# Own order for the last unit and the end of the first attention

## The chip, the cores and the metric

The kernel runs on one core of a Trainium2 chip. The metric is the device time of one execution in microseconds (us); the median of several executions counts. A core has TensorE (PE, matrix products into PSUM banks), VectorE (DVE), ScalarE (ACT), GpSimd (POOL) and SyncE (SP, here the queue of the transfers). Each engine works through its own list of instructions in order, and the lists meet only at semaphores: an instruction waits until a counter has reached a value.

## The reference

Four layers, each added to its input: attention, feed-forward with low-rank terms, attention, feed-forward, each on the layer-normalized rows. The change lies in the first attention and in what it prepares for the first feed-forward.

```python
x = x + _L0_attn_ref(_layernorm(x, axis=-1), ...)   # the first attention
x = x + _L0_ffn_ref(_layernorm(x, axis=-1), ...)
...
def _L0_attn_ref(x, Wq, Wk, Wv, Wo):                # x: (2, 512, 512)
    N_HEADS, N_KV, HEAD_DIM = 32, 8, 16
    ...
    scores = jnp.einsum('bhqd,bhkd->bhqk', q, k_h) / math.sqrt(HEAD_DIM)
    scores = jnp.where(causal[None, None], jnp.finfo(scores.dtype).min, scores)
    attn = jax.nn.softmax(scores, axis=-1)
    ctx = jnp.einsum('bhqk,bhkd->bhqd', attn, v_h)
    ctx = ctx.transpose(0, 2, 1, 3).reshape(b, t, D_OUT)
    return ctx @ Wo
```

## The kernel before

The program has five blocks one after the other: projections of the first attention (`project0`), the first attention itself (`attend0`, from 58 to 314 us), the first feed-forward, the second attention, the second feed-forward. Fp32 values are carried as a high and a low part: an operand is rounded by ScalarE ("high"), the rest is made by VectorE or GpSimd ("low"), and a product of two such operands is three products on TensorE.

`attend0` works in units. A unit `u` is a pair of key heads of one batch; there are 8 (`NU`), the last is unit 7. A unit has four query tiles `i` of 128 tokens (`QT` = 4), each with the key tiles `j` up to `i` and the two key heads `x`. In a unit:

- `turn_keys`, `turn_queries(u, i, 0)`: TensorE transposes keys and queries; VectorE and ScalarE copy them into rows.
- `scores` (L1416, L1423) into one of three score banks, and `maxima` on VectorE (L244, L1651), which frees the bank. The negative maxima of a tile are put beside the queries by two small GpSimd operations (`put_maxima`, L1982 and L1984), and `turn_queries(u, i, 1)` transposes them together (semaphore `parted`).
- `turned_scores` (L1440, L1446 to L1448): scores again, with the keys along the partitions and the maxima taken off; `exponentials` (L1846) and `high` (L1856) on ScalarE; the low half on GpSimd (L2014), 20 a unit, in order.
- `weigh` (L1461 to L1473): the values times the exponentials into the context bank `a_cbank`; `read_heads` (L1683) on VectorE copies it, `turn_back` (L1484) transposes it into `a_hbank`, `take_heads` (L1693 to L1701, four operations) divides by the sums.

When all heads of a token tile `t` are there, `turn_tile` (L1494) transposes them, `tile_high` (L1886) and `low` (L1705) make the parts `a_c_hi` and `a_c_lo`, `project_tile` (L1504 to L1506) is the output projection of twelve products of 512 columns, and `add_tile` (L1709, L1711) adds it to `x` and takes statistics. Tiles 0 to 3 (batch 0) are projected in units 5 and 6, tiles QT to QT+3 (4 to 7, batch 1) after unit 7. In unit 7 and behind it stand also the normalization of tiles 0 to 3 for the feed-forward (`variances`, `roots` on ScalarE, `inverses`, then for each tile `make_row` L1717, `turn_rows` L1515, `high_row` L1863, `low_row` L1724), the first weights of the feed-forward (`gate_up_high` L1868, the low halves on GpSimd L2021), its low-rank operand (`low_rank_high` L1872 on ScalarE, `low_rank_low` L1731 on VectorE) and the sum over the four quarters of the rows (`fold_up` L2064, `fold_high`, `fold_low` L2077).

The order is written out by hand, in one loop over the units for each of TensorE, VectorE and ScalarE. The loop runs from -1 to NU, so that unit `u` overlaps the end of unit `u - 1`, with special cases for single units: `u == NU - 1` for the rows in unit 7 and `tail` (`u == NU`) for what follows it, where only the end of unit 7 and the tiles are left. In `project_tile`, ahead of the wait for `c_ready` of tile QT, stand six products that nobody reads (`keep_busy`, L237). GpSimd's loop over the low halves is not touched. Score banks are claimed in a fixed round (`claim_score`): each claim waits until the bank's third-last user has been read. The one bank `qkbank` serves all transposes of keys, queries and tiles (`claim_qkbank`).

The changed functions:

## Time and profile before

| | us |
| --- | --- |
| three timed runs: lowest, median, highest | 1351.69, 1351.95, 1353.35 |
| the profiled execution | 1350.05 |
| its span in the profile | 1348.2 |
| TensorE busy in the span | 1307.6 (97%) |
| VectorE, ScalarE, GpSimd busy | 1037.0, 706.7, 697.0 |
| granted TensorE clock, share of full | 0.999 |

The page is of one profiled execution. Busy time of TensorE is that of its products with modelled ends, and neighbouring products overlap in it, so start-to-start distances tell more than durations. In the timeline a row gives start, duration, engine, line, operation, tiles (out<-in) and, in brackets, the idle time ahead of it with what released it. Tile names leave the numbers of buffers out; `raw` in a row of GpSimd or VectorE may be the memory that queries or head copies use.

### The profile page before, as it was taken

What the parts mean: (1) busy time and instruction counts of PE and PEld (TensorE: products, weight loads), DVE (VectorE), ACT (ScalarE), POOL (GpSimd) and SP (SyncE); (2) the same over time, 40 slices, a digit from 0 to 9 for tenths busy, and PEclk for the clock granted to TensorE, in tenths of its full rate; (3) what the DMA queues carried; (4) which work ended last, traced back from release to release, by engine and by line L of the source; (5) the groups of instructions that cost most, each with busy time, mean ns of one, the idle gap of its engine ahead of it and who ended that gap; (6) DMA issues with size and microseconds to landing.
All of it is one profiled execution on the core that took longest, in us unless ns stands there. A gap on an engine that the chain in (4) does not pass through costs nothing. (4 is left out here: it accounts for less than half of the span.)

```text
span 1348.2 us, 20450 instructions
## 1 busy us (share of the span) xinstructions
PE 1307.6 (97%) x6779; PEld 1064.2 (79%) x6779; DVE 1037.0 (77%) x2432; ACT 706.7 (52%) x1550; POOL 697.0 (52%) x643
## 2 busy tenths in 40 slices
PE   7899999988998999999999999999999999899999
PEld 5667777756776888888888888888888888688877
DVE  7889898868588887787788777877877888775553
ACT  3488887775454454445545544554545455443433
POOL 5689997772545542543444334425424433266643
PEclk9999999999999999999999999999999999999999
DMA  4100000101102110110101101101101001111222
GB/s 148 33 10 5 9 5 6 36 17 56 40 1 78 33 47 11 38 32 17 41 23 32 40 9 32 46 10 38 34 16 32 24 18 31 37 45 56 64 69 84
DMA packets 61848, 47.23 MB, mean 35 GB/s; under 512 B 12912, under 2 KB 51184, under 8 KB 61488
## 3 DMA queue, kind: packets, MB, share of 16 engines
q1 hardware_dynamic: 61744, 45.92, 11.7%
q8 instruction: 55, 0.90, 0.3%
q14 instruction: 49, 0.40, 0.1%
HBM read 41.69 MB, written 2.10 MB: 32 GB/s over the span
## 5 line engine op out<-in xcount | busy, mean ns | idle before, releaser
L2014 POOL TENSOR_TENSOR a_p_lo<-a_prob,a_p_hi 128x512 fp32r<-128x512 f32 (+1 forms) x160 | 185.5, 1186 | 26.2 <-ACT a_p_hi L1856 25.3
L244 DVE CUSTOM_DVE_ANT_0 a_score<-a_score,mask_w 128x512 f32<-128x512 f32 (+3 forms) x344 | 174.4, 548 | 7.2 <-PE a_score L1416 4.6
L738 ACT ACTIVATE a_pt_hi<-a_ring 128x512 fp32r<-128x512 f32 x160 | 94.0, 597 | 162.8 <-PE a_ring L422 162.8
L896 POOL TENSOR_TENSOR a_rot_a<-a_rot_a,a_rot_b 128x512 f32<-128x512 f32 x79 | 102.6, 1298 | 146.0 <-DVE a_rot_b L600 146.0
L729 ACT ACTIVATE a_prob<-a_score,a_nmax 128x128 f32<-128x128 f32 (+3 forms) x256 | 132.2, 530 | 57.9 <-DVE a_nmax L244 57.8
L365 PE MATMUL a_xo<-h_hi,w_both 128*128 128x512 f32 x384 | 150.5, 392 | 1.9 <-DVE a_rot_b L600 1.5
L367 PE MATMUL a_xo<-h_hi,w_both 128*128 128x512 f32 x384 | 150.3, 391 | 0.0
L366 PE MATMUL a_xo<-h_lo,w_both 128*128 128x512 f32 x384 | 149.5, 389 | 0.0
L901 POOL TENSOR_TENSOR a_p_lo<-a_rot_a,a_p_hi 128x512 fp32r<-128x512 f32 x79 | 102.4, 1296 | 65.6 <-ACT a_p_hi L755 65.6
L580 DVE TENSOR_TENSOR a_pt_lo<-a_ring,a_pt_hi 128x512 fp32r<-128x512 f32 x160 | 108.6, 687 | 31.8 <-ACT a_pt_hi L738 30.8
L574 DVE TENSOR_SCALAR a_prob<-a_prob,a_rinv 128x128 f32<-128x128 f32 (+3 forms) x256 | 106.7, 459 | 4.8
L906 POOL TENSOR_TENSOR w_both<-raw,w_both 128x512 fp32r<-128x512 f32 x45 | 59.6, 1324 | 86.3 <-ACT w_both L766 86.3
L365 PE MATMUL a_xo<-a_wo_hi,a_c_hi 128*128 128x512 f32 x256 | 102.7, 401 | 1.4 <-DVE a_c_lo L585 1.4
L755 ACT ACTIVATE a_p_hi<-a_rot_a 128x512 fp32r<-128x512 f32 x79 | 49.7, 630 | 103.4 <-POOL a_rot_a L896 103.4
L911 POOL TENSOR_TENSOR a_wo_lo<-raw,a_wo_hi 128x512 fp32r<-128x512 f32 x32 | 42.5, 1340 | 116.5 <-ACT a_wo_hi L780 116.5
L1846 ACT ACTIVATE a_prob<-a_turned 128x512 f32<-128x512 f32 (+1 forms) x160 | 87.2, 550 | 26.8 <-POOL a_p_lo L2014 13.6
L367 PE MATMUL a_xo<-a_wo_hi,a_c_lo 128*128 128x512 f32 x256 | 100.4, 392 | 0.0
L366 PE MATMUL a_xo<-a_wo_lo,a_c_hi 128*128 128x512 f32 x256 | 100.0, 390 | 0.0
L422 PE MATMUL a_ring<-ident,a_prob 128*128 128x128 f32 x640 | 93.6, 272 | 0.7 <-DVE a_pt_lo L580 0.5
L1856 ACT ACTIVATE a_p_hi<-a_prob 128x512 fp32r<-128x512 f32 (+1 forms) x160 | 88.8, 584 | 6.8 <-PE a_cbank L1462 5.2
L422 PEld LDWEIGHTS a_ring<-ident,a_prob 128*128 128x128 f32 x640 | 77.8, 140 | 17.9 <-DVE a_pt_lo L580 0.7
L365 PE MATMUL a_score<-a_p_hi 128*128 128x128 f32 (+3 forms) x256 | 87.5, 342 | 2.9 <-ACT a_prob L729 2.0
(467 smaller groups left out, 3703.1 us busy)
## 6 DMA issues: line engine op xcount, KB each, us to landing
raw<-in_L_attn_wq SPq DMA_DIRECT2D x32, 256.0 KB, 2.9
raw<-in_L_attn_wo SPq DMA_DIRECT2D x32, 256.0 KB, 2.6
raw<-in_L_gate_up_t SPq DMA_DIRECT2D x20, 256.0 KB, 3.2
raw<-in_L_down_t SPq DMA_DIRECT2D x20, 256.0 KB, 2.8
raw<-in_L_attn_wk SPq DMA_DIRECT2D x8, 256.0 KB, 2.9
raw<-in_L_attn_wv SPq DMA_DIRECT2D x8, 256.0 KB, 2.9
out<-x SPq DMA_DIRECT2D x8, 256.0 KB, 2.4
x<-in_L_attn_x SPq DMA_DIRECT2D x3, 512.0 KB, 7.8
```

Source lines behind the costliest of these rows:

```text
L244: return nc.vector.tensor_tensor_reduce(scores, scores, m.mask_w[:, T - n:T], -1.0, LARGE, ALU.add, ALU.min, to)
L365: nc.tensor.matmul(out, l_hi, r_hi, start=start, stop=False)
L366: nc.tensor.matmul(out, l_hi, r_lo, start=False, stop=False)
L367: return nc.tensor.matmul(out, l_lo, r_hi, start=False, stop=stop)
L422: last = nc.tensor.transpose(ring[n % 2][:, h * P:(h + 1) * P], prob[i % 2][:, h, j * P:(j + 1) * P], m.ident[:, :])
L574: last = nc.vector.tensor_scalar(pr, pr, rinv[:, i % 2, h:h + 1], None, ALU.mult)
L580: nc.vector.tensor_tensor(pt_lo[:, n % NPT, :], ring[n % 2][:, :], pt_hi[:, n % NPT, :].bitcast(F32), ALU.subtract).then_inc(ring_read, 1)
L729: nc.scalar.activation(prob[i % 2][:, h, 0:n], score[e % NS][:, (h % per) * n:(h % per + 1) * n], ACT.Exp, bias=nmax[:, i % 2, h:h + 1], s ...
L738: nc.scalar.activation(pt_hi[:, n % NPT, :], ring[n % 2][:, :], ACT.Copy).then_inc(pt_hi_done, 1)
L896: nc.gpsimd.tensor_tensor(of_a, of_a, of_b, ALU.add).then_inc(summed, 1)
L901: nc.gpsimd.tensor_tensor(p_lo[:, u % 2, c, :], products(u, c)[0], p_hi[:, u % 2, c, :].bitcast(F32), ALU.subtract).then_inc(p_ready, 1)
L2014: nc.gpsimd.tensor_tensor(p_lo[:, mm % NP, 0:n], prob[:, mm % NE, 0:n], p_hi[:, mm % NP, 0:n].bitcast(F32), ALU.subtract).then_inc(p_ready, 1)
```

## The change

TensorE's, VectorE's and ScalarE's loops now end with unit 6 (`range(-1, NU - 1)`), their special cases for unit 7 and the tail are gone, and each list goes on with an order of its own for unit 7 and the end. All operations of the computation are the same; their order differs. `project_tile` is cut into two halves of six products each, which may stand apart, and the six idle products are gone. On VectorE the variances stand behind the second maximum of tile 1, the inverses and row 0 behind the seventh maximum of tile 2, row 1 and the low half of row 0 between the maxima of tile 3, rows 2 and 3 behind all maxima, and `take_heads(6, 3)` too; `low_rank_low` stands behind `take_heads(7, 1)`. On ScalarE the root is first, `low_rank_high` stands in query tile 2, and `gate_up_high(1)` at the end. GpSimd's and SyncE's lists are unchanged.

The diff, cut to its core (`last` is unit 7):

```diff
-            def project_tile(t):
-                out = claim_score()
-                if t == QT:
-                    keep_busy(nc, m.ident_b, out, 6)
-                pe.wait_ge(c_ready, t + 1)
-                for k in range(KT):
+            def project_tile(t, part):
+
+                if part is EARLY_K:
+                    projections[t] = claim_score()
+                    pe.wait_ge(c_ready, t + 1)
+                out = projections[t]
+                for k in part:
                     nc.tensor.matmul(out[:, :], c_hi[:, t % 2, k, :], wo_hi[:, k, :], start=(k == 0), stop=False)
...
-                high.then_inc(projected, 1)
-                last.then_inc(scored, 1)
+                if part is LATE_K:
+                    high.then_inc(projected, 1)
+                    last.then_inc(scored, 1)
...
-            for u in range(-1, NU + 1):
+            for u in range(-1, NU - 1):
...
+            scores(last, 3, 1, 3)
+            weigh(last, 1, 0, 1)
+            weigh(last, 1, 1, 1)
+            turn_rows(1)
+            turned_scores(last, 2, 0, 1)
+            turn_queries(last, 3, 1)
+            turn_back(last, 0)
...
+            turned_scores(last, 3, 1, 0)
+            project_tile(QT, EARLY_K)
+            turned_scores(last, 3, 0, 1)
+            weigh(last, 2, 1, 1)
+            turn_tile(QT + 1)
+            weigh(last, 2, 0, 2)
+            weigh(last, 2, 1, 2)
+            turned_scores(last, 3, 1, 1)
+            project_tile(QT, LATE_K)
...
+            weigh(last, 3, 0, 3)
+            weigh(last, 3, 1, 3)
+            project_tile(QT + 2, EARLY_K)
+            turn_back(last, 3)
+            project_tile(QT + 2, LATE_K)
             turn_tile(QT + 3)
             pe.wait_ge(score_read, turned_at[QT - 1][1])
             fold_up(nc, m, hbank, 0).then_inc(m.f_made, 1)
-            assert score[count["score"] % NS] is m.shared
-            project_tile(QT + 3)
+            project_tile(QT + 3, EARLY_K)
+            project_tile(QT + 3, LATE_K)
...
+            read_queries(last, 0)
+            maxima(last, 1, 0, 1)
+            dve.wait_ge(stats_made, QT)
+            next_ln.variances(dve)
...
+            maxima(last, 2, 1, 2)
+            next_ln.inverses(dve)
+            make_row(0)
+            maxima(last, 2, 1, 3)
...
+            maxima(last, 3, 1, 3)
+            take_heads(last - 1, 3)
+            read_heads(last, 1)
+            take_heads(last, 0)
+            read_queries(last, 3)
+            make_row(2)
+            low(QT)
+            make_row(3)
+            take_heads(last, 1)
+            low_rank_low()
+            low_row(1)
+            low_row(2)
+            read_heads(last, 2)
+            low(QT + 1)
+            take_heads(last, 2)
+            add_tile(QT)
...
+            next_ln.roots(act)
+            exponentials(last, 0, 0, 0)
+            read_queries(last, 3)
+            high(last - 1, 3, 1, 3)
```

Three places in the lists. VectorE at the first rows in unit 7; `n1a_row` is a normalized row, `n1a_y` and `n1a_rstd` the inverses, L244 the maxima (two rows each). Before:

```order
L244 ISA shared,a_nmax<-shared,mask_w 128x512
L244 ISA a_nmax 128x1
L244 ISA a_score,a_nmax<-a_score,mask_w 128x512
L244 ISA a_nmax 128x1
L110 RECIPROCAL n1a_y<-n1a_sd 128x4
L111 TENSOR_TENSOR n1a_y<-n1a_y 128x4
L112 TENSOR_TENSOR n1a_y<-n1a_y,n1a_ve 128x4
L113 TENSOR_SCALAR n1a_y<-n1a_y 128x4
L114 TENSOR_TENSOR n1a_rstd<-n1a_y 128x4
L1717 TENSOR_SCALAR n1a_row<-x,n1a_mv,n1a_rstd 128x512
L244 ISA a_score,a_nmax<-a_score,mask_w 128x512
L244 ISA a_nmax 128x1
```

Now:

```order
L244 ISA a_score,a_nmax<-a_score,mask_w 128x384
L244 ISA a_nmax 128x1
L110 RECIPROCAL n1a_y<-n1a_sd 128x4
L111 TENSOR_TENSOR n1a_y<-n1a_y 128x4
L112 TENSOR_TENSOR n1a_y<-n1a_y,n1a_ve 128x4
L113 TENSOR_SCALAR n1a_y<-n1a_y 128x4
L114 TENSOR_TENSOR n1a_rstd<-n1a_y 128x4
L1820 TENSOR_SCALAR n1a_row<-x,n1a_mv,n1a_rstd 128x512
L244 ISA a_score,a_nmax<-a_score,mask_w 128x384
L244 ISA a_nmax 128x1
L244 ISA shared,a_nmax<-shared,mask_w 128x512
L244 ISA a_nmax 128x1
```

The inverses and row 0 move ahead of three maxima: behind the seventh of tile 2 instead of the second of tile 3.

VectorE where the first tile of batch 1 is added (`x<-a_score,x`); `b_st` is the low-rank operand, `a_c_lo` the low half of tile QT+1. Before:

```order
L1701 TENSOR_TENSOR head<-a_head_sum,a_hbank 128x4x2x16
L1709 TENSOR_TENSOR x<-a_score,x 128x512
L1711 BN_STATS stats<-x 128x6
L1724 TENSOR_TENSOR h_lo<-a_score,h_hi 128x4x128
L1717 TENSOR_SCALAR n1a_row<-x,n1a_mv,n1a_rstd 128x512
L1705 TENSOR_TENSOR a_c_lo<-a_qkbank,a_c_hi 128x512
```

Now:

```order
L1804 TENSOR_TENSOR head<-a_head_sum,a_hbank 128x4x2x16
L1834 TENSOR_TENSOR b_st<-head,b_st 32x2048
L1827 TENSOR_TENSOR h_lo<-shared,h_hi 128x4x128
L1827 TENSOR_TENSOR h_lo<-a_score,h_hi 128x4x128
L1786 COPY raw<-a_cbank 66x512
L1808 TENSOR_TENSOR a_c_lo<-a_qkbank,a_c_hi 128x512
L1796 RECIPROCAL a_hbank<-a_hbank 128x8
L1797 COPY a_head_sum<-a_hbank 128x128
L1799 TENSOR_TENSOR a_head_sum<-a_hbank,a_head_sum 128x128
L1804 TENSOR_TENSOR head<-a_head_sum,a_hbank 128x4x2x16
L1812 TENSOR_TENSOR x<-a_score,x 128x512
L1814 BN_STATS stats<-x 128x6
```

The low half of tile QT+1 stands ahead of the addition of tile QT, and the low-rank operand, the last but one operation of the list before, stands here. Rows 2 and 3 have gone ahead of this place.

TensorE around the last `weigh` (the first row) and `turn_back` (`a_hbank<-ident,raw`). Before:

```order
L1473 MATMUL a_cbank<-a_p_lo,vw 66x4x64
L1484 MATMUL a_hbank<-ident,raw 128x66 x4
L1504 MATMUL a_score<-wo_hi,a_c_hi 128x512
L1505 MATMUL a_score<-wo_lo,a_c_hi 128x512
L1506 MATMUL a_score<-wo_hi,a_c_lo 128x512
```

Now:

```order
L1475 MATMUL a_cbank<-a_p_lo,vw 66x4x64
L1507 MATMUL a_score<-wo_hi,a_c_hi 128x512
L1508 MATMUL a_score<-wo_lo,a_c_hi 128x512
L1509 MATMUL a_score<-wo_hi,a_c_lo 128x512
L1507 MATMUL a_score<-wo_hi,a_c_hi 128x512
L1508 MATMUL a_score<-wo_lo,a_c_hi 128x512
L1509 MATMUL a_score<-wo_hi,a_c_lo 128x512
L1486 MATMUL a_hbank<-ident,raw 128x66 x4
L1507 MATMUL a_score<-wo_hi,a_c_hi 128x512
```

Half of the projection of tile QT+2 stands between the last `weigh` and `turn_back`, the other half behind it.

## Rows read from the trace of the kernel before

Columns of a windows row: the stretch and its length; busy us (and instructions) of PE, PEld (weight loads), DVE, ACT and POOL; granted clock, share of the DMA engines, GB/s.

**Rows 1.** Windows view: ordinary unit, last unit to its last transpose of queries, then the stage's end.

```profile
161.20:187.40 26.20, 25.62 (x163) 19.45 (x162) 23.83 (x66) 22.43 (x45) 24.45 (x29) 1.00 0.02 6
...
252.30:281.30 29.00, 25.64 (x155) 18.18 (x154) 26.49 (x74) 23.75 (x47) 22.93 (x28) 1.00 0.19 42
281.30:314.30 33.00, 29.52 (x157) 21.59 (x156) 18.91 (x35) 19.35 (x36) 19.19 (x16) 1.00 0.06 17
```

**Rows 2.** TensorE's timeline in the first stretch: start, us, operation, idle before and releaser.

```profile
268.24 0.50 PE L1416 MATMUL shared<-a_k_rows,a_q_rows 128*128 128x512 f32 x1 [0.76 <-DVE a_nmax L244]
...
277.27 0.50 PE L1416 MATMUL a_score<-a_k_rows,a_q_rows 128*128 128x512 f32 x1 [1.11 <-DVE a_nmax L244]
...
278.94 0.63 PE L1515 MATMUL shared<-ident,n1a_row 128*128 128x128 f32 x4 [0.70 <-DVE a_nmax L244]
```

**Rows 3.** TensorE's timeline in the second stretch: idle products and the wait.

```profile
289.23 1.47 PE L237 MATMUL a_score<-ident_b 128*128 128x512 bf16 x6
290.35 0.59 PE L1504 MATMUL a_score<-wo_hi,a_c_hi 128*128 128x512 f32 x1
...
299.46 0.47 PE L1504 MATMUL shared<-wo_hi,a_c_hi 128*128 128x512 f32 x1 [1.80 <-DVE a_c_lo L1705]
```

**Rows 4.** TensorE's timeline in the tail and at the next block.

```profile
305.79 0.46 PE L1484 MATMUL a_hbank<-ident,raw 66*128 66x66 f32 x4 [0.81 <-DVE raw L1683]
306.06 0.48 PE L1504 MATMUL a_score<-wo_hi,a_c_hi 128*128 128x512 f32 x1
...
308.94 0.60 PE L1494 MATMUL a_qkbank<-ident,head 128*128 128x128 f32 x4
...
311.29 0.47 PE L1504 MATMUL shared<-wo_hi,a_c_hi 128*128 128x512 f32 x1
...
314.65 0.47 PE L2519 MATMUL f_tbank<-h_hi,f_lo 128*128 128x512 f32 x1 [0.33 <-PEq L1283]
```

**Rows 5.** GpSimd's timeline around the last maxima.

```profile
280.71 0.20 POOL L1982 CAST raw<-a_nmax 128x8 fp32r<-128x8 f32 x1 [2.02 <-DVE a_nmax L244]
...
281.15 12.25 POOL L2014 TENSOR_TENSOR a_p_lo<-a_prob,a_p_hi 128x512 fp32r<-128x512 f32 x10
```

**Rows 6.** VectorE's timeline: variances, one `take_heads`, then the stage's end.

```profile
266.48 1.05 DVE L102 TENSOR_SCALAR n1a_ve<-n1a_mv 128x4 f32<-128x4 f32 x1
...
277.08 0.21 DVE L1693 RECIPROCAL a_hbank<-a_hbank 128x8 f32<-128x8 f32 x1
...
278.04 0.69 DVE L244 CUSTOM_DVE_ANT_0 shared<-shared,mask_w 128x512 f32<-128x512 f32 x1
...
295.62 0.69 DVE L1709 TENSOR_TENSOR x<-a_score,x 128x512 f32<-128x512 f32 x1
...
298.63 0.68 DVE L1705 TENSOR_TENSOR a_c_lo<-a_qkbank,a_c_hi 128x512 fp32r<-128x512 f32 x1
...
311.18 2.28 DVE L1731 TENSOR_TENSOR b_st<-head,b_st 32x2048 fp32r<-32x2048 f32 x1
```

**Rows 7.** Instances of three lines: count, duration in ns (minimum/median/maximum), first and last start.

```profile
L1717 DVE TENSOR_SCALAR n1a_row<-x,n1a_mv,n1a_rstd x4: 537/857/1206, 271.8 to 297.5; 128x512 f32<-128x512 f32 x4
...
L2374 DVE TENSOR_TENSOR f_p_lo<-f_prod,f_p_hi x24: 676/686/1655, 325.5 to 399.6; 128x512 fp32r<-128x512 f32 x24
...
L237 PE MATMUL p_qbank<-p_idle x12: 379/631/631, 1.0 to 5.2; 128*128 128x512 bf16 x12
```

**Rows 8.** ScalarE's timeline: the table loads.

```profile
267.79 1.28 ACT L164 ACT_TABLE_LOAD   x1
...
269.83 1.28 ACT L1846 ACT_TABLE_LOAD   x1
```

**Rows 9.** Groups of GpSimd from 280.6 to 303.1: busy, mean ns, idle before.

```profile
L2014 POOL TENSOR_TENSOR a_p_lo<-a_prob,a_p_hi 128x512 fp32r<-128x512 f32 (+1 forms) x14 | 16.8, 1235 | 3.8 <-ACT a_p_hi L1856 3.8
```

**Rows 10.** VectorE's timeline in the next block.

```profile
337.66 1.66 DVE L2374 TENSOR_TENSOR f_p_lo<-f_prod,f_p_hi 128x512 fp32r<-128x512 f32 x1 [1.14 <-ACT f_p_hi L2165]
```

**Rows 11.** GpSimd's timeline in the next block.

```profile
338.71 3.97 POOL L2301 TENSOR_TENSOR f_d_lo<-f_d_raw,f_d_hi 128x1536 fp32r<-128x1536 f32 x1
```

More of the change, by code:

```diff
@@ new lines, in _ @@
+            weigh(last, 0, 0, 0)
+            turned_scores(last, 1, 0, 1)
+            scores(last, 3, 0, 2)
+            scores(last, 3, 0, 3)
+            weigh(last, 0, 1, 0)
+            turned_scores(last, 1, 1, 1)
+            turned_scores(last, 2, 0, 0)
+            turn_back(last - 1, 3)
+            scores(last, 3, 1, 0)
+            scores(last, 3, 1, 1)
+            scores(last, 3, 1, 2)
+            turned_scores(last, 2, 1, 0)
+            weigh(last, 1, 0, 0)
+            weigh(last, 1, 1, 0)
@@ new lines, in _ @@
+            scores(last, 3, 1, 3)
[5 more added lines that the diff above has]
+            turn_back(last, 0)
+            turned_scores(last, 2, 1, 1)
+            turned_scores(last, 2, 0, 2)
+            weigh(last, 2, 0, 0)
+            turned_scores(last, 2, 1, 2)
+            turn_back(last, 1)
+            turn_tile(QT)
+            weigh(last, 2, 1, 0)
+            turn_rows(2)
@@ new lines, in _ @@
+            weigh(last, 2, 0, 1)
+            turned_scores(last, 3, 0, 0)
+            turned_scores(last, 3, 1, 0)
[7 more added lines that the diff above has]
+            project_tile(QT, LATE_K)
+            turned_scores(last, 3, 0, 2)
+            turned_scores(last, 3, 1, 2)
+            turn_rows(3)
@@ L1799, in _ @@
                 take_heads(u - 1, 3)
-                if tail:
-                    add_tile(QT + 2)
-                    low(QT + 3)
-                    low_rank_low()
-                    dve.wait_ge(m.f_hi_done, 1)
-                    fold_low(nc, m, hbank, 0).then_inc(m.f_ready, 1)
                 maxima(u, 3, 1, 1)
```

227 lines of the change are left out of this document (160 added, 67 removed).

## The prediction

> **What bounds the kernel now.** I read the windows view first, cut where the first attention's units begin. The reader is to see how full TensorE is in an ordinary unit and how much less in the last one. An ordinary unit takes 26.2 us, TensorE being busy for all but 0.6 us of it. The last unit and the end of the stage, from the turning of its keys at 252.3 us to the last output projection at 314.3 us, take 62.0 us: 29.0 us until the unit's last transpose of queries (281.3), then 33.0 us. TensorE's busy time is 3.4 and 3.5 us short of them [rows 1]. GpSimd is the other engine near its limit in an ordinary unit: it is busy 24.45 of 26.2 us [rows 1], making the low halves of the exponentials.
>
> Next I read TensorE's own timeline, for rows that carry an idle time. In the first stretch the largest waits are 0.76, 1.11 and 0.70 us, 2.6 us in all; each ends with a maximum of VectorE, so a score bank was still unread [rows 2]. In the second, one wait stands out, 1.80 us for `a_c_lo` of tile QT+1, and besides it stand six idle products, from 289.23 to the first product of the projection at 290.35, 1.1 us [rows 3]. In the tail, TensorE waits 0.81 us for VectorE's copy of the last context bank; then follow twelve products (306.06 to 308.94, so 2.9 us), four transposes and the fold of eight products (2.35 us from 308.94 to 311.29), and twelve products more. The next block's first product starts at 314.65 us [rows 4].
>
> After that block boundary the code is the same in both kernels. So what the stage saves should arrive at the end in full. I make the sum against the profiled execution: span 1348.2 us, time 1350.05 us. The median of the three timed runs is 1351.95 us, 1.9 us higher; I take the same saving off it.
>
> **Part 1, the last unit up to 281.3 us.** Four things move: the root (`roots`, which brings two table loads) from behind the unit's first exponential to ahead of it; the variances ahead of some maxima; the inverses and row 0 ahead of the last maximum of query tile 2; and `take_heads(6, 3)` behind the last four maxima. What ends the stretch is this chain: VectorE's last maximum of tile 3, then two small GpSimd operations from 280.71 on [rows 5], then the transpose. GpSimd's long burst of low halves, from 281.15 on [rows 5], stands behind the same two operations in its queue.
>
> VectorE is busy 26.49 us of the 29.0 [rows 1], so I count what stands ahead of the last maximum on it. `take_heads` costs 277.08 to 278.04, 1.0 us [rows 6], and now comes later: a gain of 1.0 us. The rows and statistics are the same operations as before; their price depends on when they meet GpSimd. `make_row` takes between 0.54 and 1.21 us [rows 7], and the `n1a_ve` operation, of four columns only, took 1.05 us [rows 6]. The inverses and row 0 now fall where GpSimd has less to do, which may give back 0.7 us (1.21 less 0.54) or cost as much where row 1 meets it. I take 0.3. Against it: the two table loads of 1.28 us each, 2.6 us together [rows 8], now delay the unit's first exponential itself, and so GpSimd's first low half. GpSimd had 2.02 us of idle time right ahead of the two small operations [rows 5], which covers most of that; without that cover it would be paid in full. Gain of part 1: 1.3 us, so the transpose starts at about 280.0. Bounds: no gain (the delay of the exponentials comes through) and 2.6 us (all three waits gone).
>
> **Part 2, from there to the last `weigh`.** Before, this takes from 281.3 to 304.8, 23.5 us. The six idle products go, 1.1 us, at no cost elsewhere, since nobody reads them. The wait of 1.80 us goes as well [rows 3]: `low(QT+1)` stood on VectorE behind `add_tile(QT)`, a low row and row 3, which took from 295.62 to 298.63 [rows 6]; now it stands ahead of `add_tile(QT)`. The projections are cut in halves of six products, 1.4 us each, with `weigh` and `turned_scores` between. What is late next? GpSimd. Its fourteen low halves take 16.8 us, with 3.8 us idle among them [rows 9]. From 280.0 the burst can end at 296.8 at the earliest, and with half a microsecond each for ScalarE's first operand and for the last products (one 0.6 us activation, four products) the last `weigh` can end at 297.8. TensorE's own list bounds it later: 23.5 us less 1.1, less 1.8, less 0.9 us for its other waits (the 3.5 us of [rows 1] less the 1.80 and 0.81 already named) and less half a microsecond for gaps that the modelled ends hide is 19.2 us, so 299.2. TensorE's list, not GpSimd, is the bound, by about 1.4 us.
>
> One moved step reaches for that slack: `low_rank_low` (2.28 us, both operands in SBUF) ran at 311.18, when GpSimd was through [rows 6]; now it stands in the middle of the burst, behind `take_heads(7, 1)`, and rows 2 and 3 just ahead of it. The nearest row for such a meeting: another VectorE operation with both operands in SBUF took 1.66 us [rows 10], where its kind's median is 0.69 [rows 7], and GpSimd's neighbour of 1536 columns took 3.97 us [rows 11], 0.1 us over three times the 1.29 us of a 512-column one (16.8 us over twelve full and two half ones [rows 9]). So VectorE waits about 1 us, and GpSimd loses between nothing and 2.28 us. At nothing the last `weigh` ends at 299.2; at 2.28 us and a wait of VectorE for each of the two rows, at 301.2 (297.8 plus 2.3 plus two times 0.54). I take 300.6, nearer the upper end: the step is three times as long as the one in [rows 10], and the exponentials behind it wait for GpSimd's results, so the loss is passed on. Part 2 then takes 20.6 us, a gain of 2.9 us (bounds 1.0, if only the idle products go, and 4.3).
>
> The Trainium skill, "SBUF — State Buffer", section "Who interferes with whom", says that a VectorE instruction with two SBUF inputs and a GpSimd instruction that reads SBUF exclude one another, and that the second to issue blocks until the first is done. The VectorE side agrees with [rows 10]; the GpSimd side of [rows 11] shows less than a full block. By the rule, GpSimd would lose the whole 2.28 us, and the last `weigh` would end at 301.2.
>
> **Part 3, the tail.** Behind the last `weigh` now stand six products (1.4 us) in place of a wait: they cover the copy of the context bank, whose wait was 0.81 us [rows 4]. The second six cover `take_heads` (1.0 us), and the fold (its share of the 2.35 us, about 2.0) covers ScalarE's and VectorE's halves of the last tile (0.6 and 0.7 us). Gain 0.9 us with the issue of the transposes; bounds 0.5 and 1.0. `low_rank_low` no longer stands ahead of `fold_low`, but TensorE reached the boundary no earlier than VectorE did, so that adds nothing.
>
> **The sum.** 1.3 + 2.9 + 0.9 = 5.1 us. Profiled execution: 1350.05 - 5.1 = 1344.95 us; median of the runs: 1351.95 - 5.1 = 1346.85 us.
>
> **The rivals.** (a) GpSimd and VectorE hardly disturb each other: part 2 gains 4.3, together 6.5 us, 1345.45 us. For it: the small loss in [rows 11]. With the upper bounds of all parts it is 7.9 us, 1344.05 us. (b) The exponentials pay for the root, and the burst for the moved steps: parts 0.3, 1.0 and 0.9, together 2.2 us, 1349.75 us. For it: VectorE keeps strict order, and each of its waits holds maxima or copies behind; against: the 2.02 us of idle time. (c) The change does less than it says: the idle products stood in a time in which TensorE would have waited for `a_c_lo` anyway, and the halves only move the 1.80 us. Then parts 1 and 3 remain, 2.2 us, the same time as (b). (d) Slower: the idle products kept TensorE's clock up. The granted clock is 1.00 in both stretches [rows 1], the upper level of 2.4 GHz, also over the wait of 1.80 us. At the lower level, 1.2 GHz, an idle product took 631 ns [rows 7], against 379 for the shortest of that row: 0.25 us more. Were the clock to fall in the tail, its 32 products would cost 8.0 us: 1351.95 - 5.1 + 8.0 = 1354.85 us. From 21 such products on it eats the whole gain. Against: the waits become shorter, and other products take the place of the idle ones.
>
> **How the numbers follow.** Chances: the forecast (gain 3.5 to 6 us) 0.50; (a) 0.24; (b) and (c) together 0.20; (d) 0.06. A measurement of this kernel can tell about 0.2%, 2.7 us, from no change. Of (b) and (c) a quarter lies beyond that, 0.05. Faster by more: 0.50 + 0.24 + 0.05 = 0.79; within: 0.15; slower: 0.06. The range of 8 in 10 runs from a gain of 7.7 us (nearly all of (a)) to one of 1.5 us (most of (b) and (c)): 1344.2 to 1350.5 us.
>
> **What the changed profile would show.** Part 1: the small GpSimd operations on the last maxima at 279.4 to 280.0 instead of 280.71. Part 2: no wait over 0.8 us ahead of a product of `a_c_hi`; `b_st` on VectorE inside GpSimd's burst, at 2.3 us if it waits for nothing and 3 us or more if it does; the last `weigh` near 300.6. Part 3: no wait at the last `turn_back`, the next block's first product near 309.5. Wrong it would be if GpSimd starves in the unit's first half, if `weigh` waits for low halves over 2 us in all, or if the granted clock falls.

## The result, and the profile after

The median is 1344.49 us (1343.57 to 1345.51, 4 runs) against 1351.82 us (4 runs) for the kernel before: ratio 0.9941, 95% interval 0.9929 to 0.9952. Times 1351.95 us that is 1343.97 us (1342.4 to 1345.5), where 1346.85 us was forecast: faster, as forecast, but by 8.0 us instead of 5.1, and 0.2 us under the low end of the range. The changed kernel run again (the experiment `c0`) gave 1343.91 us and a ratio of 0.9946 (0.9934 to 0.9957). Its profiled execution took 1345.09 us, span 1343.3 us.

Four landmarks on TensorE cut the stage: the turning of unit 7's keys, the last turning of queries, the last `weigh`, the next block's first product.

| us | before | after | gained | forecast |
|---|---|---|---|---|
| keys to last turning of queries | 29.00 | 27.02 | 2.0 | 1.3 |
| to last `weigh` | 23.43 | 20.12 | 3.3 | 2.9 |
| to next block's first product | 9.96 | 8.77 | 1.2 | 0.9 |
| stage | 62.39 | 55.91 | 6.5 | 5.1 |
| behind the stage, to the end of the span | 1033.55 | 1035.35 | -1.8 | 0 |

(The keys are turned at 252.26 us before and at 252.04 after.) So there are two things to explain: 1.4 us more in the stage than forecast, and what happened outside it. Windows view of the kernel after, the stretches of [rows 1] (columns as there):

```profile
161.20:187.40 26.20, 25.62 (x165) 19.47 (x163) 23.84 (x66) 22.45 (x46) 24.46 (x29) 1.00 0.03 6
252.10:279.10 27.00, 26.01 (x156) 18.69 (x154) 24.94 (x72) 24.74 (x46) 22.70 (x27) 1.00 0.20 46
279.10:307.60 28.50, 27.34 (x149) 20.86 (x149) 19.58 (x38) 18.20 (x36) 21.37 (x16) 1.00 0.07 19
```

TensorE is 1.0 and 1.2 us short of being always busy, where it was 3.4 and 3.5 short. VectorE's busy time in the first stretch fell from 26.49 to 24.94 us, part of it because two operations left the stretch. TensorE's timeline, the rows that stand against [rows 2 to 4]:

```profile
262.31 0.45 PE L1418 MATMUL a_score<-a_k_rows,a_q_rows 128*128 128x384 f32 x1 [0.27 <-DVE a_nmax L1754]
...
270.76 0.33 PE L1474 MATMUL a_cbank<-a_p_hi,vw 128*66 128x256 f32 x1 [0.32 <-POOL a_p_lo L2179]
...
288.82 0.34 PE L1474 MATMUL a_cbank<-a_p_hi,vw 128*66 128x256 f32 x1 [1.09 <-POOL a_p_lo L2179]
...
299.30 0.39 PE L1507 MATMUL a_score<-wo_hi,a_c_hi 128*128 128x512 f32 x1
...
300.70 0.41 PE L1486 MATMUL a_hbank<-ident,raw 66*128 66x66 f32 x4
...
307.95 0.47 PE L2684 MATMUL f_tbank<-h_hi,f_lo 128*128 128x512 f32 x1 [0.33 <-PEq L1284]
```

All waits of [rows 2], the 1.80 us of [rows 3] and the 0.81 us of [rows 4] are gone. One new wait came, 1.09 us for a low half of GpSimd. The last `weigh` is followed at once by half a projection, and `turn_back` waits for nothing. GpSimd's and VectorE's timelines show where the 1.09 us is from:

```profile
278.52 0.20 POOL L2147 CAST raw<-a_nmax 128x8 fp32r<-128x8 f32 x1 [0.80 <-DVE a_nmax L244]
```

```profile
285.86 2.32 DVE L1834 TENSOR_TENSOR b_st<-head,b_st 32x2048 fp32r<-32x2048 f32 x1
```

```profile
286.18 2.58 POOL L2179 TENSOR_TENSOR a_p_lo<-a_prob,a_p_hi 128x256 fp32r<-128x256 f32 x1
```

and so do GpSimd's groups from 279.3 to 300 us (busy, mean ns | idle before):

```profile
L2179 POOL TENSOR_TENSOR a_p_lo<-a_prob,a_p_hi 128x512 fp32r<-128x512 f32 x12 | 15.6, 1325 | 0.6 <-ACT a_p_hi L1986 0.4
L2179 POOL TENSOR_TENSOR a_p_lo<-a_prob,a_p_hi 128x256 fp32r<-128x256 f32 x2 | 3.3, 1670 | 0.1
```

The two half-width low halves took 3.3 us together, so the other one took 0.76 us. The one that met `low_rank_low` started 0.32 us behind it, took 2.58 us and ended 0.6 us behind its end. VectorE did not wait (2.32 us, against 2.28 in [rows 6]); GpSimd did.

Why VectorE was quicker in the first stretch is seen by its timeline, before:

```profile
270.58 0.62 DVE L111 TENSOR_TENSOR n1a_y<-n1a_y 128x4 f32<-128x4 f32 x1
...
274.75 1.21 DVE L1717 TENSOR_SCALAR n1a_row<-x,n1a_mv,n1a_rstd 128x512 f32<-128x512 f32 x1
```

and after, with all instances of `make_row` behind:

```profile
268.10 0.16 DVE L111 TENSOR_TENSOR n1a_y<-n1a_y 128x4 f32<-128x4 f32 x1
...
272.82 0.55 DVE L1820 TENSOR_SCALAR n1a_row<-x,n1a_mv,n1a_rstd 128x512 f32<-128x512 f32 x1
```

```profile
L1820 DVE TENSOR_SCALAR n1a_row<-x,n1a_mv,n1a_rstd x4: 545/592/1116, 268.9 to 283.8; 128x512 f32<-128x512 f32 x4
```

Rows 0 and 1 took 0.55 and 1.21 us before and 0.55 us each after; the L111 operation took 0.62 us before and 0.16 after. That is 1.1 us less on VectorE, and `take_heads` is 0.9 us more (run `e7` below): together the 2.0 us of part 1. The 1.1 us is read from the two timelines; no run isolates it.

Behind the stage the code is the same, yet 1.8 us were lost there in this execution. The windows behind the stage, after:

```profile
315.00:317.00 2.00, 0.26 (x2) 0.13 (x2) 1.80 (x8) 0.95 (x3) 0.24 (x1) 1.00 0.25 94
317.00:319.00 2.00, 2.00 (x7) 1.57 (x8) 0.98 (x3) 0.48 (x1) 0.00 (x0) 0.56 0.00 0
319.00:321.00 2.00, 2.00 (x7) 1.33 (x6) 1.04 (x2) 1.09 (x2) 1.48 (x1) 0.58 0.00 0
321.00:323.00 2.00, 2.00 (x12) 1.68 (x11) 1.31 (x3) 1.12 (x2) 1.09 (x2) 1.00 0.00 0
```

The granted clock fell to its lower level, 1.2 GHz, for about 3.4 us, right behind a wait of 1.74 us for VectorE's first product of the feed-forward (the product that ends it starts at 316.87). The wait is there before as well (1.72 us), without the fall. The fall is not all of the 1.8 us. Against the run `c0` below, which has no fall there, VectorE's operations, counted from the block boundary, are 1.1 us late behind the fall, still 1.0 us late up to 830 us behind the boundary, and 1.7 us from then on, where the clock stays at 1.00. At that place one of the two operations of a row took 1.1 us longer (the first two rows: after and `c0`; the third: GpSimd's operation beside them, after):

```profile
1137.97 1.87 DVE L574 TENSOR_SCALAR a_prob<-a_prob,a_rinv 128x384 f32<-128x384 f32 x2
...
1137.54 0.75 DVE L574 TENSOR_SCALAR a_prob<-a_prob,a_rinv 128x384 f32<-128x384 f32 x2
...
1138.33 1.29 POOL L934 TENSOR_TENSOR w_both<-raw,w_both 128x512 fp32r<-128x512 f32 x1 [2.03 <-ACT w_both L772]
```

Were these the change's doing, or chance? And the medians differ by 7.3 us, more than the stage gained, though this execution's span is only 4.9 us shorter. The first experiments ask that.

### The profile page after: what moved, and what is told of

Its sections match the earlier page's. It is cut to its first block and busy times, and to the rows that moved or that the text cites. A ratio compares the mean times of both kernels' runs of the same rounds, so it can differ in the third digit from the quotient of the medians.

```text
span 1343.3 us, 20439 instructions
## 1 busy us (share of the span) xinstructions
PE 1308.2 (97%) x6773; PEld 1065.4 (79%) x6773; DVE 1037.2 (77%) x2432; ACT 706.3 (53%) x1550; POOL 698.3 (52%) x643
## 5 line engine op out<-in xcount | busy, mean ns | idle before, releaser
L244 DVE CUSTOM_DVE_ANT_0 a_score<-a_score,mask_w 128x512 f32<-128x512 f32 (+3 forms) x344 | 174.5, 549 | 6.7 <-PE a_score L1418 4.1
```

The source lines that it names most:

```text
L244: return nc.vector.tensor_tensor_reduce(scores, scores, m.mask_w[:, T - n:T], -1.0, LARGE, ALU.add, ALU.min, to)
```

## The experiments

The stage's parts come from each run's trace at the four landmarks; three profiled executions with the changed lists gave 55.91, 55.89 and 55.93 us, so one execution without a fall of the clock in the stage settles tenths of a microsecond there. A run without a ratio was executed once, and only its stage is read.

**The changed kernel again, and each half of the change alone.** The edit of the next two: the change's explicit lists up to a cut and the lists of before behind it, or the other way round, both without idle products.

> The changed kernel again, beside the next three. In its profiled execution the stage from the turning of the last unit's keys to the next block's first product took 55.9 us where the kernel before took 62.4, so 6.5 us less, but the span shrank by only 4.9 us: the granted clock was down to 0.5 for about 3.4 us in the feed-forward that follows, near 317 to 320 us. Theory A (the dip comes in most executions of both kernels, and the profiled execution of the kernel before happened to be without it): the stage again takes 55.9 us, the median is 6.5 to 7.5 us under that of the kernel before, and the dip is there again. Rival B (the dip belongs to the change, because the idle products or the phase are gone): the dip is there in every execution and the kernel before never has it; then the median is about 4.9 us lower.

> The change's lists up to the last turning of queries (TensorE), the last reading of the turned queries (VectorE) and the low half of the 2,1,1 exponentials' operand (ScalarE); behind these the lists of the kernel before, with whole projections, but without the six idle products. Theory A (the parts add up: 2.0 us to the last turning of queries, 3.3 us to the last weighing, 1.2 us behind it, of which the idle products are 1.1): the last turning of queries starts near 279.1 us, 27.0 us behind the turning of the keys, and the stage takes 62.4 - 2.0 - 1.1 = 59.3 us. Rival B (GpSimd's burst sets what follows, so an earlier start of it is given back in waits of the old order): the turning of queries as early, but the stage takes over 60.5 us.

> The lists of the kernel before up to the same points, and behind them those of the change (rows made behind the maxima, halves, no idle products). Theory A (the parts add up): the last turning of queries stays near 29.0 us behind the turning of the keys; the last weighing and the tail gain 4.5 us, so the stage takes 57.9 us. Rival B (most of the gain of the later part is only possible because of the free room that the first part makes): the stage takes over 59 us, with waits ahead of the weighings for low halves of GpSimd.

| us | to queries | to last `weigh` | tail | stage | median (ratio) |
|---|---|---|---|---|---|
| before | 29.00 | 23.43 | 9.96 | 62.39 | |
| c0 | 27.01 | 20.10 | 8.78 | 55.89 | 1343.91 (0.9946) |
| first part alone | 27.02 | 23.67 | 9.95 | 60.64 | 1350.39 (0.9988, 0.9979 to 0.9996) |
| second part alone | 28.99 | 21.65 | 8.78 | 59.42 | 1348.41 (0.9975, 0.9967 to 0.9984) |

In `c0` the stage is the same and the fall in the feed-forward is not there:

```profile
315.00:317.00 2.00, 0.70 (x4) 0.23 (x2) 1.80 (x7) 0.92 (x3) 0.09 (x1) 1.00 0.52 197
317.00:319.00 2.00, 1.57 (x8) 1.17 (x8) 1.55 (x4) 0.98 (x2) 0.15 (x1) 1.00 0.03 11
```

Behind the stage it takes 1033.59 us, as the kernel before does to 0.04 us. So neither the fall nor the longer operation belongs to the change, and neither theory of `c0` holds as it stands: the fall is a chance of the execution. The halves do not add up: 1.75 and 2.97 us alone, 6.5 together. For the first part rival B holds: the burst starts 2.0 us earlier, and the old order behind it gives 0.2 back. Where the six idle products are left out, it shows a wait:

```profile
290.45 0.47 PE L1507 MATMUL a_score<-wo_hi,a_c_hi 128*128 128x512 f32 x1 [1.00 <-DVE a_c_lo L1808]
...
299.45 0.47 PE L1507 MATMUL shared<-wo_hi,a_c_hi 128*128 128x512 f32 x1 [1.80 <-DVE a_c_lo L1808]
```

With the second part alone, waits of 0.40 us for the copy of the context, 0.65 and 0.21 for exponentials and 1.00 for a low half stand in the burst: rival B there too.

**The idle products.** In the kernel before they are taken out; in the changed one they are put back at the same projection.

```diff
-                if t == QT:
-                    keep_busy(nc, m.ident_b, out, 6)
```

> The kernel before, with only the six idle products ahead of the projection of tile QT taken out. The prediction counted them at 1.1 us, at no cost elsewhere. Theory A (they filled a wait for a_c_lo of that tile, as rival (c) had it; the run with the first part alone showed a wait of 1.00 us in their place): a wait of about 1.0 us stands there now, the stage takes 62.3 us instead of 62.39, and the granted clock stays at 1.00. Rival B (a true 1.1 us of TensorE's time): the stage takes 61.3 us.

> The changed kernel with the six idle products again ahead of the first half of the projection of tile QT. Theory A (in the kernel before they stood in a wait of 1.00 us and cost 0.1 us; in the new order no wait stands there, so they cost what they take): the part from the last turning of queries to the last weighing takes 21.1 to 21.5 us instead of 20.1, less what the wait of 1.09 us for GpSimd behind them gives back. If that wait gives it all back (rival B), it takes 20.1 to 20.4 us and the wait shrinks to nearly nothing.

Without them the kernel before waits 1.00 us in their place:

```profile
290.58 0.47 PE L1502 MATMUL a_score<-wo_hi,a_c_hi 128*128 128x512 f32 x1 [1.00 <-DVE a_c_lo L1703]
...
299.56 0.47 PE L1502 MATMUL shared<-wo_hi,a_c_hi 128*128 128x512 f32 x1 [1.79 <-DVE a_c_lo L1703]
```

The 1.79 us ends 0.1 us later than in [rows 3], after keys turned 0.2 us later: leaving the idle products out gave 0.1 us. (The stage took 63.85 us, since the clock fell behind the second wait, see below.) Put back in the changed kernel they cost nothing either: the stage takes 55.87 us, and the wait of 1.09 us for GpSimd is gone in their place, rival B. The idle products were worth about nothing in both orders.

**The low-rank step, moved out of GpSimd's burst.** Once to where the kernel before had it, once to GpSimd, which stood idle for 4.45 us between its two weight parts.

```diff
             take_heads(last, 1)
-            low_rank_low()
...
             add_tile(QT + 2)
+            low_rank_low()
             dve.wait_ge(m.f_hi_done, 1)
```

> The changed kernel with low_rank_low (2.3 us on VectorE, both operands in SBUF) put back behind add_tile of the last tile but one, where the kernel before had it. Theory A (in GpSimd's burst it holds up GpSimd's low halves, and that is the wait of 1.09 us ahead of a weighing near 289 us): the wait goes, the low half that took over 3 us shrinks to its usual 1.3 us, and the stage takes 54.8 us instead of 55.9, if nothing in the tail waits for the moved step. Rival B (GpSimd's burst bounds the end of the stage anyway, or another VectorE step takes its place): the wait moves and the stage takes 55.6 us or more. Rival C: the moved step holds up the last fold or the next block's first low-rank product, and the gain of the wait is lost behind the stage.

```diff
             for n in range(2):
+                if n:
+                    pool.wait_ge(m.w_ready, 1)
+                    pool.wait_ge(m.b_hi_done, 1)
+                    at = m.b_st[64:96, :]
+                    nc.gpsimd.tensor_tensor(at, b_raw[64:96, :], at.bitcast(F32), ALU.subtract).then_inc(m.b_ready, 1)
+                    pool.wait_ge(m.b_ready, 1)
                 pool.wait_ge(m.w_hi_done, n + 1)
```

> The changed kernel with the low-rank operand's low half made by GpSimd, behind its first weight part, where it had stood idle for 4.4 us; VectorE's step inside the burst is gone. Theory A (the step cost the stage 1.27 us through GpSimd in the middle and would cost VectorE's last chain 1.1 us at the end, as the run with it put last showed, so a place on neither is free): the part from the last turning of queries to the last weighing takes 18.8 us, the tail 8.8 us, the stage 54.6 us instead of 55.9, and nothing waits for it behind the stage, if its 2048 columns take GpSimd near 5.2 us (four times the 1.29 us of a 512-column one) and end by 306 us. Rival B (VectorE's copies and sums of the tail meet it and wait): the tail is over 9.5 us.

| us | to last `weigh` | tail | stage | median (ratio) |
|---|---|---|---|---|
| changed (c0) | 20.10 | 8.78 | 55.89 | 1343.91 (0.9946) |
| last on VectorE | 18.83 | 9.87 | 55.70 | 1345.23 (0.9951, 0.9937 to 0.9965) |
| on GpSimd | 18.81 | 8.79 | 54.63 | 1343.14 (0.9940, 0.9927 to 0.9952) |

In both the wait of 1.09 us is gone and the last `weigh` comes 1.3 us earlier: that is the price of the step in the burst. Put last, it makes VectorE late instead (rival C, and 1.1 of the 1.3 us go). VectorE's last steps, then the next block's first product with its wait:

```profile
304.68 2.28 DVE L1834 TENSOR_TENSOR b_st<-head,b_st 32x2048 fp32r<-32x2048 f32 x1
306.99 0.69 DVE L2242 TENSOR_TENSOR f_lo<-a_hbank,f_hi 128x512 fp32r<-128x512 f32 x1
```

```profile
308.01 0.48 PE L2684 MATMUL f_tbank<-h_hi,f_lo 128*128 128x512 f32 x1 [1.44 <-PEq L1284]
```

On GpSimd it took 4.60 us and hid in its idle time. GpSimd's groups of that run over the same stretch as above:

```profile
L2178 POOL TENSOR_TENSOR a_p_lo<-a_prob,a_p_hi 128x512 fp32r<-128x512 f32 x12 | 15.6, 1323 | 1.0 <-ACT a_p_hi L1985 0.8
L2188 POOL TENSOR_TENSOR b_st<-head,b_st 32x2048 fp32r<-32x2048 f32 x1 | 4.6, 4602 | 0.1
L2178 POOL TENSOR_TENSOR a_p_lo<-a_prob,a_p_hi 128x256 fp32r<-128x256 f32 x2 | 1.5, 748 | 0.1
```

The half-width low halves are at 748 ns each instead of 1670: GpSimd had lost 1.84 us, and its full-width ones nothing (1325 and 1323). The stage came out at 54.63 us where 54.6 was expected. Behind the stage this execution took 1034.0 us, 0.4 more than `c0`; the medians differ by 0.8 us, within their intervals. This version has the best median of all that ran, though not by more than the measurement tells apart from the changed kernel.

**The halves.** Projections whole, at their second halves' places.

```diff
-            project_tile(QT, EARLY_K)
             turned_scores(last, 3, 0, 1)
...
+            project_tile(QT, EARLY_K)
             project_tile(QT, LATE_K)
```

> The changed kernel with the projections of tiles QT, QT+1 and QT+2 whole again, each where its second half stands. Theory A (the halves matter only where one of them covers a wait: the first half of QT+2 covers the copy of the last context bank, the other two merely spread work): the tail behind the last weighing is 0.8 us longer, 9.6 instead of 8.8 us, and the part ahead of it is unchanged at 20.1 less 0.1 us, so the stage takes 56.7 us. Rival B (the halves of QT and QT+1 also give time to GpSimd's low halves): the part ahead of the last weighing grows by over 0.5 us as well, and the stage takes over 57.2 us.

To the last `weigh` 21.49 us (1.4 more), tail 9.78 (1.0 more), stage 58.30: rival B. TensorE's waits of that run:

```profile
287.54 0.49 PE L1442 MATMUL a_turned<-a_q_max,a_k_rows 128*128 128x512 f32 x1 [1.32 <-ACT a_prob L1976]
...
290.47 0.34 PE L1474 MATMUL a_cbank<-a_p_hi,vw 128*66 128x256 f32 x1 [1.06 <-POOL a_p_lo L2179]
...
303.32 0.47 PE L1486 MATMUL a_hbank<-ident,raw 66*128 66x66 f32 x4 [0.78 <-DVE raw L1786]
```

Early halves cover waits for exponentials in the burst, besides the copy of the context bank.

**Part 1, step by step.** `take_heads(6, 3)` back among the maxima; the root back behind the first exponential; the inverses and row 0 back behind three more maxima.

```diff
             maxima(last, 3, 1, 0)
+            take_heads(last - 1, 3)
             maxima(last, 3, 1, 1)
             maxima(last, 3, 1, 2)
             maxima(last, 3, 1, 3)
-            take_heads(last - 1, 3)
```

> The changed kernel with take_heads(6, 3) back behind the first of the last four maxima, where the kernel before had it. The prediction counted 1.0 us of part 1 for it. Theory A (the last maximum sets the last turning of queries): the last turning of queries starts 0.9 to 1.0 us later, 28.0 us behind the turning of the keys, and half of that or more reaches the next block. Rival B (another step, such as the reading of the turned queries, holds it): it starts within 0.3 us of 27.0, and the stage takes 55.9 us.

```diff
-            next_ln.roots(act)
             exponentials(last, 0, 0, 0)
             read_queries(last, 3)
             high(last - 1, 3, 1, 3)
+            next_ln.roots(act)
```

> The changed kernel with the root, and so its two table loads of 1.28 us, behind the unit's first exponential again, as in the kernel before; VectorE's early inverses now wait for it. The prediction feared that the earlier root would hold up the exponentials and with them GpSimd. Theory A (in either place the two loads stand ahead of the same exponentials, and GpSimd's idle time covers them): the last turning of queries within 0.2 us of 27.0 us behind the keys. Rival B (the inverses, and the maxima behind them on VectorE, now wait for the root): the last turning of queries is 0.5 us or more later.

```diff
-            next_ln.inverses(dve)
-            make_row(0)
             maxima(last, 2, 1, 3)
             maxima(last, 3, 0, 0)
             maxima(last, 3, 0, 1)
+            next_ln.inverses(dve)
+            make_row(0)
```

> The changed kernel with the inverses and row 0 behind three more maxima on VectorE, where the kernel before had them (behind maxima 3,0,1). Theory A (part 1 gained 1.0 us beyond take_heads because these steps, together with the earlier root, fill a time in which VectorE would wait for TensorE's scores and TensorE for VectorE's maxima): the last turning of queries comes 28.0 us behind the keys instead of 27.0, with waits of over 0.5 us for maxima on TensorE. Rival B (the gain came from the root and from the order of TensorE's list alone): it comes within 0.3 us of 27.0.

`take_heads`: 27.94 us to the last turning of queries, 0.93 later as expected, and 56.51 for the stage, so 0.6 us reach the end. The root: rival B, and more than it said, 29.88 us, a stage of 58.70; some of that is a fall of the clock from 274 to 278 us, right behind the wait shown below. VectorE's inverses now wait for the root, and TensorE, through GpSimd's `put_maxima`, for the maxima behind them:

```profile
270.39 0.18 DVE L110 RECIPROCAL n1a_y<-n1a_sd 128x4 f32<-128x4 f32 x1 [2.16 <-ACT n1a_sd L164]
```

```profile
273.09 0.66 PE L1398 MATMUL a_qkbank<-ident,w_both 128*128 128x128 f32 x4 [2.62 <-POOL w_both L2149]
```

The inverses late: 32.14 us, stage 61.00, with a wait on TensorE of 3.28 us for row 0, which its own list now turns early, and the clock at the lower level for 7 us from within that wait. So neither step has a price of its own: root, inverses, row 0 and the place of its turning belong together, and with one of them put back alone the last turning of queries comes later than in the kernel before (29.00 us).

**The wait of 1.80 us alone.** In the kernel before, `low(QT+1)` goes ahead of the sum, and the idle products go.

```diff
                 if tail:
+                    low(QT + 1)
                     add_tile(QT)
                     low_row(2)
                     make_row(3)
-                    low(QT + 1)
```

> The kernel before with two edits: no idle products, and low(QT+1) ahead of add_tile(QT), low row 2 and row 3 on VectorE. The prediction counted the wait of 1.80 us for that low half as gone with this order. Theory A (the two edits gain the 1.80 us and no more, since the idle products stood in a wait of their own): the wait for a_c_lo near 299 us goes or shrinks to 0.3 us, the one of 1.00 us near 290 us stays, and the part from the last turning of queries to the last weighing takes 21.7 us instead of 23.4. Rival B (low(QT+1), with its turn ahead of the sum, waits for its tile and holds up the sum and the copy of the next context bank): another wait of 1 us or more takes its place, and the part takes over 22.7 us.

> The kernel before with no idle products and with low(QT+1) ahead of add_tile(QT), as looked at once with a fall of the granted clock from 279 to 283 us. Theory A (the reordered low half gains its 1.80 us, the idle products nothing): without a fall in the stage the last weighing comes 50.5 us behind the keys instead of 52.4, the wait of 1.00 us near 290 us stays, and the stage takes 60.5 us. Rival B (the idle products' 1.1 us come back as well once the 1.80 us are gone): the stage takes 59.5 us.

Both executions gave the same: the wait of 1.80 us is gone, that of 1.00 us stays, and the stage takes 61.02 and 61.11 us. Both times the clock fell from 279 to 283 us, in the middle of the stage, and made the turning of queries 1.4 us late. The gain of 1.3 us holds with that fall in it; without it the edit would be worth between 1.3 and 2.7 us (20.7 or 20.8 us from there to the last `weigh`, against 23.43, where 21.7 was expected). The clean price stays open, and so does the choice between the two theories of the second run.

**The clock.** Six idle products in the feed-forward's wait, in the changed kernel and in the version with the step on GpSimd; and the kernel before profiled again.

```diff
             up_lora(0, 2, 0)
+            keep_busy(nc, m.ident_b, out[QT - 1], 6)
             up_base(0, 1, 1)
```

> The changed kernel with six idle products in the feed-forward that follows, ahead of the product that waits 1.74 us for VectorE's first product (it starts at 316.87 us in the changed kernel). Theory A (the clock falls there because TensorE has little work between 312 and 317 us, so that it is the gap and not the change that costs 1.7 us): the granted clock stays at 1.00 through 316 to 322 us, and the kernel is 1.5 to 1.8 us faster than the changed kernel in every execution that had the dip. Rival B (the dip has another cause, such as the phase of the clock's control, or it moves elsewhere): the clock falls nonetheless, at the same place or a little later, and the time is the changed kernel's or 0.3 us more.

> The same as the last, with six idle products in the feed-forward's wait of 1.74 us. Of six profiled executions with the changed tail four had the granted clock at 0.5 for some 3.4 us behind that wait, of four others none. Theory A (the little work ahead of that place lets the clock fall, and the idle products hold it): the clock stays at 1.00 there, and the mean granted clock of the timed executions is 0.001 higher; the median is about 1 us lower than without. Rival B (the falls are as frequent with the products; only their places differ): the clock and the median are those of the run without, within 0.5 us.

> The kernel before, profiled again. Theory A (its time is 1349.4 to 1350.1 us with one fall of the clock and grows by about 1.7 us with each further one): stage 62.4 us, rest of the program 1033.6 us, and the time above 1349.5 us is explained by the number of falls within 0.5 us. Rival B (executions differ by something else, such as the transfers at the start): at the same number of falls the span differs by over 1 us, and the difference lies in the first 50 us.

The medians with them were 1344.93 and 1343.95 us, against 1343.91 and 1343.14 without: no gain. The clock stayed at 1.00 at that place in both, but of the ten profiled executions with the changed tail and without these products only five had the fall there, so two executions prove little. Both kernels had falls at other places too (near 9 to 12, 28, 36 and 70 us, some at the very end).

The kernel before, again, took 1354.07 us with a stage of 63.88 us. Its windows behind the wait of 1.80 us, which ended at 301.17:

```profile
300.00:302.00 2.00, 0.83 (x4) 0.73 (x5) 1.03 (x2) 1.73 (x4) 2.00 (x3) 1.00 0.02 4
302.00:304.00 2.00, 2.00 (x7) 1.58 (x6) 0.00 (x0) 0.00 (x0) 2.00 (x3) 0.58 0.04 8
304.00:306.00 2.00, 2.00 (x8) 1.51 (x8) 0.32 (x1) 0.00 (x0) 1.97 (x2) 0.56 0.00 0
```

So here the clock fell inside the stage, and that cost 1.5 us (63.88 less 62.39), with the six idle products in place. The same was seen in `e1`, the kernel before without them. Of the four profiled executions that have the wait of 1.80 us two show this fall; of the twelve with the changed tail none shows one between 295 and 310 us. `c1` had three falls more, near 9, 37 and 71 us. Theory A, that the number of falls explains the time, fails by its own measure: one fall and 1350.05 us in the first execution, four and 1354.07 in this one, where 1.7 us each would give 1355.1. And of the 4.0 us, 0.8 arose behind the stage, where the clock stayed at 1.00. They arose at one operation of VectorE in the feed-forward (the first row is the kernel before, the second `c1`), with GpSimd at work in both:

```profile
330.89 0.68 DVE L2374 TENSOR_TENSOR f_p_lo<-f_prod,f_p_hi 128x512 fp32r<-128x512 f32 x1
...
334.14 1.82 DVE L2374 TENSOR_TENSOR f_p_lo<-f_prod,f_p_hi 128x512 fp32r<-128x512 f32 x1
```

So executions of the same code differ by such meetings as well as by falls: the part behind the stage took 1033.5 us in `e6` and 1035.2 in `e1`, with the clock at 1.00 throughout it in both.

## Why the prediction was right or wrong

**What bounds the kernel** was right: TensorE's waits in the last unit and the idle time of the tail went, and the stage's gain of 6.5 us was there at the next block's first product.

**Part 1** was forecast at 1.3 us and gained 2.0. The term that was mis-sized is the 0.3 us for the rows and statistics. The prediction had named the mechanism (operations that meet GpSimd's take longer) and bounded it at 0.7; it measured 1.1 us on VectorE. But the 1.21 us that it read as room for the inverses and row 0 was row 1's; row 0 had taken 0.55 us before as well. The gain was 0.66 us on row 1 and 0.46 on one operation of the inverses (L111), for which it had no row. `take_heads` was right (1.0 forecast, 0.93 measured). The fear that the earlier root holds up the exponentials did not come true: GpSimd's idle time right ahead of the two small operations shrank from 2.02 to 0.80 us and was not used up. What the forecast had not seen is how much the earlier root is needed: left where it was, it costs up to 2.8 us of the stage, with the fall of the clock that its wait was followed by.

**Part 2** was forecast at 2.9 and gained 3.3 us. The price of `low_rank_low` in the burst was right: 1.4 us forecast as delay of the last `weigh`, 1.3 measured. VectorE did not wait in it, though, where a wait of about 1 us was forecast. The signs for this part held: the 1.09 us stand ahead of a `weigh`, for which up to 2 us were allowed, and no wait stands ahead of a product of `a_c_hi`. The Trainium skill, "SBUF — State Buffer", section "Who interferes with whom", says that of two such instructions the second to issue blocks until the first is done. The trace agrees: VectorE's step started at 285.86, GpSimd's operation 0.32 us behind it, and this one ended only 0.6 us behind VectorE's end. It lost 1.84 us and not 2.32, as it started later, and TensorE's slack took a third of that.

The other side was mis-sized: TensorE's list without that step bounds the part at 18.8 us, where the prediction had 19.2. And two of its terms were wrong in kind. The six idle products' 1.1 us, "at no cost elsewhere", were a wait for `a_c_lo` of tile QT with another name, as rival (c) had it; alone they give 0.1 us. That time was gained all the same, since VectorE now makes that low half ahead of row 3, `take_heads` and the copy of the context bank, for which it had waited (two rows before, one after):

```profile
288.96 0.69 DVE L1683 COPY raw<-a_cbank 66x512 f32<-66x512 f32 x1 [2.68 <-PE a_cbank L1473]
289.57 0.68 DVE L1705 TENSOR_TENSOR a_c_lo<-a_qkbank,a_c_hi 128x512 fp32r<-128x512 f32 x1
...
283.16 0.69 DVE L1808 TENSOR_TENSOR a_c_lo<-a_qkbank,a_c_hi 128x512 fp32r<-128x512 f32 x1 [0.96 <-ACT a_c_hi L2016]
```

And the halves have a worth in the burst, 1.4 us, where the prediction gave them one only in the tail.

**Part 3** was forecast at 0.9 and gained 1.2 us, above its bound of 1.0; whole projections lose 1.0 of it. For the other 0.2 us no run shows the cause.

**The rivals.** (a) gave 6.5 us, and the stage gained 6.5 us, but not by its mechanism: GpSimd and VectorE do disturb each other. (b) fell. (c) was right in its first half and wrong in what it made of it. (d), the clock, fell: the idle products didn't keep the clock up (it fell with them in place, in `c1`), and the changed kernel showed no fall in the tail. Its price was too high as well: it counted 8.0 us for a tail wholly at the lower level, where the fall in `c1` cost 1.5.

**From the profiled execution to the median.** "I take the same saving off it" is the step that put the time out of the range: the stage's 6.5 us lie inside it, and 8.0 us do not. The profiled execution of before, 1.9 us under its median, had one fall of the clock. Over the 43 executions of before whose granted clock is listed the mean clock is 0.9967 and the median time 1351.7 us; over nine of the changed kernel 0.9977 and 1343.9. At a clock of 0.999 or more the means are 1350.2 us (10 executions) and 1343.75 us (3), which differ by 6.5 us: the stage's gain. What the medians show beyond it, 0.8 to 1.5 us, can be the clock's: the mean clocks differ by 0.001, which is 2.7 us at the lower level and so 1.35 us of time (an estimate). A part of that can be the fall behind the 1.80 us wait, which the changed kernel doesn't have: seen in two of four executions at 1.5 us, it would be worth 0.75 us on average (an estimate). That the clock is the cause isn't shown. Nine executions are few, and at one listed clock, 0.999, those of the kernel before run from 1349.43 to 1351.72 us, so VectorE's meetings with GpSimd can have a share. How the 1.5 us divide stays open.

## What to carry to other kernels

An idle product ahead of an operation shows that the time is there, not that it can be had: look for what the operation would wait for if the idle product were gone. A sum of steps taken one by one from one order can be too low where they cover each other's waits: here two halves of a change gave 1.75 and 2.97 us alone and 6.5 together. Before the profiled execution's saving is taken off a median, count the falls of the granted clock in it, look for operations of VectorE that are longer beside GpSimd in one execution than in another, and ask which waits of the old kernel could bring a fall on. Here two of four executions with the wait of 1.80 us had a fall behind it, and none of the twelve with the changed tail had one there.

## What was not expected of the hardware

The granted clock fell to 1.2 GHz for 3 to 4 us (7 in `e14`) at waits of 1.7 to 3.3 us, with TensorE busy on either side, and in some executions of the same program and not in others; in `e8` and `e8b` it fell where the waits just ahead were 1.11 and 0.70 us. Where its cost can be read by itself, a fall cost 1.0 us (feed-forward), 1.4 (`e8`) and 1.5 (`c1`). An operation of VectorE with four columns took 0.62 us where GpSimd worked and 0.16 where it didn't; one of 512 columns took 1.21 us over most of a low half of GpSimd, and 0.55 where it started near the end of one. The same operation of the same program took 0.68 us in one execution and 1.82 in another, both beside GpSimd. GpSimd made 2048 columns of 32 partitions in 4.60 us, less than four times the 1.29 us that it takes for 512 columns of 128.
